# Fused group norm, quantised 3x3 convolution and residual: another start-up order for image 0's load, the combination table and filler matmuls

### What does this kernel compute?

```python
# x: (32, 128, 56, 56) f32; w: (128, 128, 3, 3)
fact  = gamma * rsqrt(var + 1e-5)
ws    = w * fact[:, None, None, None]
delta = max(abs(ws), axis=(1, 2, 3)) / 127           # one step per output channel
wq    = clip(round(ws / delta), -128, 127) * delta
n     = group_norm(x, groups=32)                      # mean and variance over 4 channels x 56 x 56
y     = conv3x3(n, wq, padding=1)
d     = delta[:, 0, 0, 0]
y     = y + round((beta - mean * fact) / d) * d
out   = x + where(y >= 0, y, 0.125 * y)
```

### What was edited?

Image 0's first three chunks are loaded by ScalarE's own DMA queue as its first instruction, while SyncE's queue carries the weights and then the other three pieces. GpSimd, not VectorE, clears and fills `combine` (the fill stands behind its power for the batch norm). TensorE runs 8 identity matmuls behind the first group of combined filters and 28 behind the third. `first_image_shift` runs behind the first `rest` piece in place of ahead of it.

```diff
+        def load_rows(eng, n):
+
+            lo = sum(LOADS[:n]) * CROWS * W
+            hi = lo + LOADS[n] * CROWS * W
+            eng.dma_start(xt[:, 0, lo:hi], x_d[0, :, lo:hi]).then_inc(x0_in[n], 16)
...
         def _(sp):
             for n, (lo, hi) in enumerate(((0, VECTORS + WHALF), (VECTORS + WHALF, VECTORS + 2 * WHALF))):
                 sp.dma_start(packed[:, lo:hi], weights[:, lo:hi]).then_inc(w_in[n], 16)
-            for n, chunks in enumerate(LOADS):
-                lo = sum(LOADS[:n]) * CROWS * W
-                hi = lo + chunks * CROWS * W
-                sp.dma_start(xt[:, 0, lo:hi], x_d[0, :, lo:hi]).then_inc(x0_in[n], 16)
+            for n in range(1, len(LOADS)):
+                load_rows(sp, n)
...
+            gp.memset(combine[:, :, :, :], 0.0).then_inc(combine_ok, 1)
             gp.wait_ge(const_ok, 1)
             gp.wait_ge(prep, 1)
             gp.tensor_tensor(rsq[:, :], vareps[:, :], power[:, :], ALU.pow).then_inc(rsq_ok, 1)
 
+            gp.wait_ge(ident_ok, 2)
+            gp.wait_ge(combine_ok, 1)
+            for dy, form, times in ((0, 0, 2.0), (0, 1, 1.0), (0, 2, 1.0), (1, 1, 1.0), (1, 2, -1.0),
+                                    (2, 1, 1.0), (2, 2, 1.0), (2, 3, -2.0)):
+                gp.tensor_scalar(combine[:, dy, form, :], ident[:, :], times, 0.0, ALU.mult, ALU.add).then_inc(combine_ok, 1)
             gp.wait_ge(wclip_ok, 2)
             differences(FIRST_SET)
             group_scale(0)
...
         @block.scalar
         def _(act):
+            load_rows(act, 0)
             act.wait_ge(eps_ok, 1)
...
-            dve.memset(combine[:, :, :, :], 0.0).then_inc(combine_ok, 1)
...
-            dve.wait_ge(ident_ok, 2)
-            dve.wait_ge(combine_ok, 1)
-            for dy, form, times in ((0, 0, 2.0), (0, 1, 1.0), (0, 2, 1.0), (1, 1, 1.0), (1, 2, -1.0),
-                                    (2, 1, 1.0), (2, 2, 1.0), (2, 3, -2.0)):
-                dve.tensor_scalar(combine[:, dy, form, :], ident[:, :], times, None, ALU.mult).then_inc(combine_ok, 1)
...
-                if n == 0:
-                    first_image_shift()
                 dve.wait_ge(early_head, n + 1)
                 dve.tensor_tensor(edge_words(rest, 0)[:, r0:r1, :], piece.rearrange("p (r w) -> p r w", w=W),
                                   edge_words(head, 0)[:, r0:r1, :], ALU.subtract).then_inc(early_rest, 1)
+                if n == 0:
+                    first_image_shift()
...
             form_weights(0)
+            pe.wait_ge(wT_ok, 1)
+            warm(8)
             pe.wait_ge(average_ok, 3)
             pe.wait_ge(chan_ok, 1)
             group_average(mid[1][:, 0, 0:1], chan[:, 0:1], gmean_done)
...
             form_weights(2)
+            pe.wait_ge(wT_ok, 1)
+            warm(28)
```

### What does the profiler show before the change?

The page is one execution under the profiler, slowest core; times in us unless marked ns, Lnnn a source line. Parts: engine busy times, 40 slices in busy tenths (PEclk is TensorE's granted clock), DMA queues, the critical chain, the costliest instruction groups (busy, mean ns, idle before and its releaser), DMA issues.

```text
span 103.9 us, 2073 instructions; the slowest of 8 cores (102.9 to 103.9 us)
## 1 busy us (share of the span) xinstructions
PE 88.4 (85%) x654; PEld 63.4 (61%) x654; DVE 78.2 (75%) x117; ACT 74.3 (71%) x100; POOL 54.0 (52%) x40
## 2 busy tenths in 40 slices
PE   0009876599999999999998999999999999899960
PEld 0009752378866668857884777488748865648550
DVE  4683974988999778976799399858894951992980
ACT  2346474787999598799898989998889519906160
POOL 5220293039999369206922399298026998133500
PEclk9999999769999999999999999999999999999999
DMA  1979999998120304015001700340034000420165
GB/s 23 279 155 294 327 319 322 333 328 286 47 110 0 117 0 199 0 75 235 0 0 37 276 5 3 157 159 0 0 149 163 0 0 6 199 110 0 65 255 188
DMA packets 3898, 13.56 MB, mean 131 GB/s; under 512 B 432, under 2 KB 1072, under 8 KB 3504
## 3 DMA queue, kind: packets, MB, share of 16 engines
q1 hardware_dynamic: 3888, 13.44, 38.4%
HBM read 7.01 MB, written 6.42 MB: 129 GB/s over the span
## 4 chain that ended last, share of the span: by engine, by line
PE 59%; DVE 9%; issue 8%; DMA 8%; POOL 6%; ACT 6%; SPq 1%; DVEq 0%; ACTq 0%; POOLq 0%
PE rows L873 27%; PE rows L926 15%; PE mid L911 15%; DMA xt<-in_x 8%; POOL pairs L393 3%; DVE stats L706 2%; DVE prest L658 2%; POOL pairs L390 2%; ACT phead L514 2%; PE mid L811 1%; DVE pairs L651 1%; ACT unused L451 1%; ACT rows L499 1%; ACT xn L488 1%; DVE wclip L729 1%
## 5 line engine op out<-in xcount | busy, mean ns | idle before, releaser
L873 PE MATMUL rows<-head,wT 128*128 128x280 f16 (+2 forms) x144 | 36.5, 291 | 2.1 <-DVE rest L759 2.1
L873 PE MATMUL rows<-rest,wT 128*128 128x280 f16 (+2 forms) x144 | 36.3, 291 | 0.0
L390 POOL TENSOR_TENSOR pairs<-xt 128x1008 f32<-128x1008 f32 x8 | 20.7, 2593 | 11.1 <-DVE wclip L729 6.1
L658 DVE SCALAR_TENSOR_TENSOR prest<-pairs,scale,phead 128x2016 f16<-128x2016 f32 x8 | 22.8, 2849 | 3.4 <-ACT phead L514 3.4
L926 PE MATMUL rows<-phead,wF 128*128 128x280 f16 (+1 forms) x96 | 21.6, 272 | 0.0
L926 PE MATMUL rows<-prest,wF 128*128 128x280 f16 (+1 forms) x96 | 21.6, 272 | 0.0
L911 PE MATMUL mid<-phead,wF 128*128 128x504 f16 x48 | 18.1, 377 | 0.8 <-issue 0.5
L873 PEld LDWEIGHTS rows<-head,wT 128*128 128x128 f16 x144 | 14.6, 101 | 6.8 <-issue 2.8
L911 PE MATMUL mid<-prest,wF 128*128 128x504 f16 x48 | 18.1, 377 | 0.0
L514 ACT ACTIVATE phead<-pairs,scale 128x2016 f16<-128x2016 f32 x8 | 15.8, 1974 | 3.0 <-POOL pairs L393 2.5
L318 POOL TENSOR_TENSOR rest<-xn,head 128x616 f16<-128x616 f32 x6 | 8.0, 1328 | 18.1 <-ACT xn L488 18.1
(11 more groups left out here) (99 smaller groups left out, 113.9 us busy)
## 6 DMA issues: line engine op xcount, KB each, us to landing
xt<-in_x SPq DMA_DIRECT2D x3, 1568.0 KB, 18.4
out<-xt SPq DMA_DIRECT2D x7, 504.0 KB, 2.9
out<-xt SPq DMA_DIRECT2D x7, 280.0 KB, 2.2
xt<-in_x SPq DMA_DIRECT2D x2, 392.0 KB, 9.1
xt<-in_x SPq DMA_DIRECT2D x1, 588.0 KB, 7.8
out<-xt SPq DMA_DIRECT2D x2, 252.0 KB, 2.7
packed<-in_weights SPq DMA_DIRECT2D x1, 290.0 KB, 4.1
packed<-in_weights SPq DMA_DIRECT2D x1, 288.0 KB, 4.1
```

Of the source, the lines that this page charges most:

```text
L390: gp.tensor_tensor(pairs[:, k % RING, 0:SROWS, :].rearrange("p r w -> p (r w)"), xt[:, i, (lo - 1) * W:(hi - 1) * W], xt[:, i, (lo + 1) * ...
L658: dve.scalar_tensor_tensor(words(prest, u), pairs[:, k % RING, :, :], scale[:, i, :], words(phead, u), ALU.mult, ALU.subtract).then_inc(pr ...
L873: ins = pe.matmul(rows[u % 2][:, b, 0:r1 * W - r0 * W], wT[:, tap, :], part[:, e % 2, r0 + dy:r1 + dy, dx:dx + W], start=(tap == 0 and par ...
```

### How long did it take before?

| what | value |
|---|---|
| time, median of 3 runs (lowest to highest) | 105.0 us (104.73 to 105.26) |
| the profiled execution's own time; span of its slowest core (core 4) | 105.45 us; 103.9 us |
| spans of cores 0 to 7 | 103.6, 103.1, 103.7, 103.3, 103.9, 103.7, 102.9, 103.5 us |
| mean granted TensorE clock of cores 0 to 7 | 0.984, 0.998, 0.977, 1.000, 0.984, 1.000, 0.983, 0.984 |
| busy share of core 4's span | TensorE 85%, VectorE 75%, ScalarE 71%, GpSimd 52% |
| chain that ended last, by engine | TensorE 59%, VectorE 9%, issue 8%, DMA 8%, GpSimd 6%, ScalarE 6% |
| GB/s of core 4 in the first five slices of 2.6 us | 23, 279, 155, 294, 327 |
| the two weight loads (290 and 288 KB), issue to landing | 4.1 us each |
| image 0's first piece (588 KB), issue to landing | 7.8 us |

### What was expected?

Bound by loads and VectorE's fixed order up to the first unit, then mostly TensorE; 0.6 (loads) + 0.1 (table) + 0.1 (shift) + 0.1 (clock) = 0.9 us saved from 105.0, giving 104.1 us, range 103.3 to 105.0.

### Did it help?

The edit cost 2.0% of the run time.

The changed kernel takes 107.06 us (median; 106.95 to 107.29) where the kernel before takes 105.0 us: a ratio of 1.020, 95% interval [1.0165, 1.0234]. It is slower by about 2.1 us. Some runs, one of the kernel before at 115.49 us among them, fell in a slower state of the chip and are in none of the medians here. The profiled execution took 107.12 us, its slowest core (core 2) has a span of 105.5 us, and the eight spans run from 103.9 to 105.5 us (before: 102.9 to 103.9).

The account below looks back on a forecast made before the run.

Parts of the forecast that it names:

- the size of the weights' delay: Weights share the DMA engines with 588 KB more: landing 0.5 to 1 us later, work behind vareps moving with it.
- a gain of 0.6 us: Start of the kernel: image 0's earlier first and last pieces, netted against the later weights, save 0.6 us.
- The gain on the other side: Before VectorE's statistics: first piece there when VectorE has the step size, at most 1.53 us of idle time saved.
- The second gain, from the stretch of low DMA rate: Image 0's last piece comes earlier, the same bytes starting without the 155 GB/s slice; counted within the 0.6 us.
- The table's 0.1 us of gain: The table's 2.2 us leave VectorE, but ended there about when the weights landed: 0.1 us gained.
- The shift's 0.2 us: The shift's 0.2 us leaves the path to the first matmul; half of it, 0.1 us, counted.
- The fillers in front of the first unit: They keep TensorE's clock up at the first unit: some 1.5 us of TensorE, mostly lost, counted as 0.1 us.
- the reading of the cores' spans by clock: Before, cores at 0.998 to 1.000 average 103.4 us, the other five 103.5, so the clock gain is mostly lost.
- The way to a slower time that the prediction named: Before the first unit: 28 fillers take 3.1 us against 2.15 of wait, 8 add 0.4, weights 0.5: 106.2 us; slower 0.07.
- the average pace of the 44: Fillers on TensorE priced at 0.11 us each (4.85/44) in the slower case.

### Why was the prediction wrong?

The forecast was 104.1 us, faster by 0.9; the kernel became 2.1 us slower, 107.06 against 105.0 us.

**The main cause is the load.** Image 0's first piece, put on ScalarE's queue beside the weights, takes the DMA engines from the weights. With the load alone moved, the kernel took 106.55 us, ratio 1.016 [1.0133, 1.0182], and its slowest span grew by 1.6 us (105.0 against 103.4; whole change 105.5). With the load back on SyncE's queue and the 8 fillers out, it took 104.86 us, ratio 0.9995 [0.998, 1.001]. In the trace the two weight loads take 7.5 and 7.9 us from issue to landing in place of 4.1 each on the slowest core, and the first instruction that needs them starts at 8.65 us in place of 5.41. Of the 2.10 us that the first unit starts later there, 1.69 us come from the late weights; the other 0.41 us appear behind the statistics, in VectorE's work on the group mean.

**The step that failed is the size of the weights' delay.** The prediction put the landing 0.5 to 1 us later, without a working, and netted it against an earlier image to a gain of 0.6 us. The numbers at hand gave more: at the 279 GB/s of the second slice before, 588 KB are 2.2 us by estimate. The first weight load took 4.8 to 7.5 us over the cores where it had taken 3.0 to 4.1, the instruction behind it moved by 0.6 to 3.2 us (5.97 to 8.65 us against 5.41), and the late cores set the time. Rows of the two queues start in about equal numbers, and a row of the image has 4704 bytes against 2320 of the weights, so the weights had a third of the bytes until the image was nearly in. The Trainium skill, "DMA: Bandwidth & Descriptors", section "Issuing engines are not separate DMA queues", says that DMAs issued by different engines run on the same 16 DMA engines and interleave; the packets of this trace agree (37 and 33, then 40 and 44 started in the same us).

**Sharing does not explain all of it.** In every pair of neighbouring cores (0 and 1, 2 and 3, and so on) one core was late and the other early: the weights' first reader started at 8.3 to 8.7 us on cores 0, 2, 5 and 6 and at 6.0 to 7.2 us on cores 1, 3, 4 and 7. With the load alone moved, and with the whole change but the 8 fillers, each pair again had a late and an early core. In the first 3 us of its loads a late core moved 199 to 215 GB/s and an early one 273 to 291; before, every core moved 223 to 274. What the cores of a pair share was not tested, so why one of them falls behind stays open.

**The gain on the other side was real, and bounded as said.** VectorE had idled 1.53 us for the image's first piece, and after the change it does not. That is all that the earlier piece could give: of 3.24 us of delay 1.69 us reached the clips on the slowest core. The second gain, from the stretch of low DMA rate, did not come. That slice rose from 155 GB/s to 202, and to 221 with the load alone moved, but the slice ahead of it fell from 279 to 234 and 224, so the first three slices moved no more.

**The table's 0.1 us of gain hid a delay of 0.4.** With the table on GpSimd, VectorE starts the subtraction of the group mean 1.38 us or more after the aggregation in every run; with the table on VectorE, 0.98 us on cores at full pace. From the end of the group average it is 0.51 to 0.53 us against 0.11 or 0.12, on every core of every profile, those at half pace too. GpSimd itself is not late: on the slowest core the table is done by 11.6 us (2.13 us from 9.49) and first read at about 15.5. The delay is 0.45 us in VectorE after its wait has ended. That it goes with the moved instructions is shown; why is not. What it costs at the end is not settled either. With the load back and no 8 fillers the slowest span is 103.3 us with the table on GpSimd and 103.4 us with it on VectorE. With the load moved, the kernel with the table on GpSimd, the 28 fillers and the later shift took 0.46 us more than the load alone. That fits the 0.4 us, and the 28 fillers and the shift by themselves left the slowest span at 103.4 us, but no run adds the table to the load by itself.

**The shift's 0.2 us was not on the path.** The first rest piece starts 0.44 us after the start of the head piece that it reads, with the shift between them (18.22 to 18.66 us) and without (20.32 to 20.76): the shift filled a wait.

**The fillers in front of the first unit do keep the clock up, and it is worth next to nothing, as forecast.** All of the first unit is at 1.00, the higher of the two levels, where core 4 before had 0.50. With the 28 fillers and the later shift alone, the slowest span is 103.4 us, the same as before, although the times of those runs were 105.5 to 106.7 us for a reason that lies in no core's span. On this the reading of the cores' spans by clock was right.

**The way to a slower time that the prediction named has one right part.** It priced the fillers at 0.11 us, the average pace of the 44, and the weights at 0.5 us. Its terms (0.95, 0.4 and 0.5 us) add up to 1.85 us; its 106.2 us comes out only with the 0.6 us of gain taken off. The 28 ran in 1.73 us, 0.06 us each, and ended before the first rest piece was ready (20.94 against 21.27 us). Lateness of the weights was the right part, at several times its price. The 8 fillers changed nothing in the time here: without them the changed kernel took 107.01 us, ratio 1.021 [1.0179, 1.0246]. They did hold the group average on cores 0, 3 and 5 (2.13 us or more from the aggregation to the subtraction, 1.38 or 1.39 on every core without them). Where the weights are on time they do harm: with the load back on SyncE's queue the kernel took 106.03 us with them, 104.86 without. There the slow cores are those on which TensorE runs at about half pace when it transposes the weights (nine transposes in 1.15 us against 0.73), and the group average, due at 14.50 us, starts at 16.06 behind 0.85 us of fillers.

### What carries over to other kernels?

A load moved to a second queue does not run beside the first for free. Look at the row sizes of both, since the queue with the longer rows took more than half of the bytes here. Two loads of 128 rows each, one row for one, end at about the same time (their last packets 5.7 and 6.3 us after the first on the slowest core): so price the one that is needed first as if it had to wait for the bytes of both, and take the slowest core's rate. Moving an input earlier gains at most the idle time that the trace shows in front of its first reader, so anything that it delays must be smaller than that. Fillers that sit in program order ahead of a short, critical matmul should be priced at TensorE's slower pace on the slowest core, not at the average.

### What did the runs show that was not expected?

The delay of a shared load is unlike from core to core within one run: 4.8 to 7.5 us for the same 290 KB, with the same program on all cores, and in each pair of neighbouring cores one is late.

A load that joins late, beside longer rows, can do far worse than one that starts with the other queue: the same 588 KB took 7.7 us beside the weights and 14.2 us when issued behind them, beside image 1. Which of the two counts, the later issue or the longer rows, was not separated.

A granted clock of 1.00 can stand where the trace has no record of the clock. With the load back on SyncE's queue, core 0's transposes, combined filters and 8 fillers (nine transposes in 1.15 us) lie in this window:

```profile
12.70:16.40 3.70, 3.62 (x23) 1.00 1.03 325
```

The first record of that core's clock in the trace is at 16.27 us, so the 1.00 ahead of it is no measurement. On core 7 of the same run, whose records start at 9.86 us, the column reads 0.50 from 14 to 15 us, where equal matmuls take as long. Early in a program the durations of equal matmuls tell the pace.
